# An attention and expert kernel: three of a group's four products with the values are issued one or two steps earlier

## The chip, the cores and the metric

The kernel runs on one core of one Trainium2 chip. The metric is the device time of one execution in microseconds (us). The program is the same from run to run; the inputs are fixed by a seed.

## What is computed

Eight sequences of 512 tokens, 128 wide, go through one transformer layer:

```
q = rope(x @ wq);  k = rope((x @ w_down) @ wk_up);  v = (x @ w_down) @ wv_up      # 16 heads of 8
scores = q k^T / sqrt(8);  a key's page of 32 may not lie behind the query's page
x = layernorm(x + softmax(scores) v @ wo)
n = rmsnorm(x) * norm_weight
p = sigmoid(n @ router);  the best 2 of 8 experts, weights divided by their sum
x = layernorm(x + relu(n @ sw1 + sb1) @ sw2 + sb2 + sum over the 2 of relu(n @ ew1 + eb1) @ ew2 + eb2)
```

## The kernel before

Every engine runs the same list of steps, `for step in range(FIRST, LAST)`, and each emits in a step what falls due there. So the place of a piece of work in the step list is its place in the queue of its engine, and each engine takes its queue strictly in order. TensorE (PE) makes all matrix products, VectorE (DVE) the row maxima of the scores and most small work, ScalarE (ACT) the exponentials, GpSimd (POOL) the rotary sums, the norms and the scatters to the experts, SyncE (SP) most DMAs.

**Groups and places.** A group is 4 heads of one sequence; there are 32 (`GROUPS`), four to a batch (a batch is one sequence, b = 0 to 7). Each group has ten slots of 512 columns and takes ten steps, two slots to every even step. At a step, group M has its scores made for the row maxima (`max_scores`, line 643), and a group three or four before it, X, has them made a second time, transposed, for the exponentials (`exp_scores`, line 623). `sx` (0 to 9) is the place of the step within group X; the maxima stand at the slot sx + 4 (modulo 10) of their group. The bounding positions of the text are these places sx. At an even place TensorE issues, in this order: the maxima's scores of two slots (line 660), the exponentials' scores of two slots (line 638), then, in some places, a product with the values (`pv`, line 678), then whatever else is due.

**Banks.** The maxima's scores go to two pairs of PSUM banks in turn (`D_PAIRS`), and VectorE frees a pair with one reduction over 1024 columns (lines 1071, 1073, 1076). The exponentials' scores go to three banks in turn (`A_BANKS`), and ScalarE frees each with one exponential of 512 columns (line 867), which writes one of 14 buffers of `probs`. The projections, the turned heads, the product with wo and the ranks take their turn in the pairs; the maxima's transposes, the values, the turned attention, the turned xn and the router take theirs in the three banks.

**Products with the values.** For a group, `pv(G, kt)` multiplies the quarter kt of the keys with the values, for 4 heads side by side in four column strips of the array, in float32. Quarter 0 covers 512 queries, quarter 1 384, quarter 2 256, quarter 3 128. All go to one bank, `PV_BANK`; each waits for the exponentials that it reads:

```
pe.wait_ge(*done("exp", G * SLOTS + {0: GH, 1: 2 * GH, 3: 2 * GH, 2: SLOTS}[kt] - 1))
if kt == 0:
    pe.wait_ge(s_outT, G // 2)
```

Quarter 0 is issued at place 9 of its own group. Quarters 1, 3 and 2 are issued in the next group, at places 2, 3 and 6 (line 718). After the quarter 2 of every second group ScalarE copies the bank to `outT` (line 874, after the exponentials of place 6), and the next quarter 0 waits for that copy.

**Other work in TensorE's queue**, all of it behind the line of the products with the values in the same step:
- the values of a batch (line 738, 8 matmuls), at place 0, in seven of the groups after the first
- the turn of the finished heads (line 767), at places 0 and 1, in six groups; VectorE's reciprocal and scaling (lines 1128, 1132) wait for it and stand in VectorE's queue between the maxima of places 0 and 2
- the turn of xn (line 792), at place 1, in five groups
- the transposes of the maxima (line 729), at place 2, in every second group; ScalarE copies them out (line 879), and SP stores and reloads them into the operands of a later batch half, whose exponentials' scores wait for that
- the projections for q (line 754), at place 4, and for k, at place 7; VectorE's rotary product (line 1108) waits for each
- the turn of the attention (line 776), at place 5, the product with wo (line 784) and the router (line 800), at place 8; VectorE's sum at line 1152 waits for the product with wo

After the last group (step END) the feed-forward part follows: 39 tiles of 256 rows for the routed experts and 16 pairs for the shared one, with hidden layer (lines 691 to 693) and output (line 702) on TensorE.

Of the kernel before, what the change touches and what calls it, by code (L numbers as in the profile page):

```python
# [45 lines left out]
def build(nc, x, xT_in, wq2, w_downT, wkv_up, wo, norm_weight, router_wT, sw1, sw2, sb2, b1T_in,  # L46
# [158 lines left out]
    with ctx:  # L205
# [419 lines left out]
        def tensor_program():  # L625
# [40 lines left out]
            def pv(G, kt):  # L666
                b, g = divmod(G, NG)
                a, second = divmod(g, 2)
# [3 lines that stand above are left out]
                    pe.wait_ge(*done("values", b))  # L672
                at = {0: (0, 0), 1: (GH, 0), 3: (GH, 3 * P)}
                for i in range(GH):
                    width = T - kt * P
                    s, c = (2 * GH + 1 - i % 2, 2 * P * (i // 2)) if kt == 2 else (at[kt][0] + (i ^ 1), at[kt][1])
                    window = GH * VW * second + VW * i
                    ins = mm(psum[VW * i:VW * (i + 1), PV_BANK, kt * P:T],  # L678
                             v_aug[b % 2][:, 2 * kt + a, window:window + VW],
                             probs[:, probs_at(G, s), c:c + width], start=(kt == 0 and not second),  # L680
                             stop=(kt == 2 and second == 1), skip_group_check=True, tile_position=(0, VW * i))
                ins.then_inc(s_pv, 1)
# [23 lines left out]
            for step in range(FIRST, LAST):  # L706
# [8 lines left out]
                        exp_scores(X, sx + 1, i)  # L715
                if sx == 9 and 0 <= X < GROUPS:
                    pv(X, 0)
                for kt, at in ((1, 2), (3, 3), (2, 6)):
                    if sx == (at if X < GROUPS else 0) and 1 <= X <= GROUPS:
                        pv(X - 1, kt)  # L720

# [36 lines left out]
                for c in range(2):  # L758
                    for b in finishing(f"heads{c}", step):
# [4 lines left out]
                        for j in range(2):  # L764
                            at = (2 * c + j) * P
# [709 lines left out]

        sync_program()
        tensor_program()
        scalar_program()
        vector_program()
# [90 lines left out]
```

## Time and profile before

| | us |
|---|---|
| runs | 598.02, 598.50, 601.92 |
| median | 598.5 |
| profiled execution | 596.9 |
| its span, first to last instruction | 595.6 |
| mean granted TensorE clock in it | 0.942 |

A row of the timeline gives start and duration in us, the engine, the line of the kernel, the operation, what it writes and reads with their sizes, and in brackets how long the engine sat idle before it and what ended that. PE is TensorE's matmuls, PEld its weight loads. Ends of matmuls are modelled. In the chain of waits each piece has its start, its share of the chain in us and what it is. Lines refer to the kernel before.

### The profile page before, as it was taken

The page shows a single profiled execution, that of the slowest core. Times are in us where ns is not written, and L with a number is a line of the kernel's source. Part 1 is how long each engine was busy: PE and PEld are TensorE (multiplying, and loading weights), DVE is VectorE, ACT ScalarE, POOL GpSimd, SP SyncE. Part 2 cuts the span into 40 slices and gives each one's busy share as a digit, 9 for nine tenths or more (in the row PEclk, how much of TensorE's full clock was granted, in tenths as well). Part 3 has the DMA queues.
Part 4 walks back from the last instruction along what each step waited for, and adds up shares of the span by engine and source line. Part 5 has one row for each costly group of instructions (what it writes and reads, how often), then busy time and mean ns, then how long its engine had stood idle before and what let it go on. Part 6 is the DMA issues. An engine that isn't in the chain of part 4 may idle for free.

```text
span 595.6 us, 12214 instructions
## 1 busy us (share of the span) xinstructions
PE 480.0 (81%) x4180; PEld 315.1 (53%) x4180; DVE 441.9 (74%) x1104; ACT 333.2 (56%) x718; POOL 289.9 (49%) x315
## 2 busy tenths in 40 slices
PE   6155898899698797896775877988778899989993
PEld 2021233335244343342331425988778899989993
DVE  2388778888998999989596755758855478888285
ACT  1002576776667676666565676635433465545586
POOL 5322203542576475564608173243356546666485
PEclk9766899999999999999899899997989899999998
DMA  5666355513344143334501511221231222221293
GB/s 128 154 157 92 91 130 121 112 52 96 81 106 106 35 110 93 93 92 102 173 5 55 145 32 41 72 66 56 82 110 52 76 59 71 73 72 56 81 287 94
DMA packets 50880, 55.22 MB, mean 93 GB/s; under 512 B 7634, under 2 KB 44258, under 8 KB 49474
## 3 DMA queue, kind: packets, MB, share of 16 engines
q1 hardware_dynamic: 45394, 43.69, 29.7%
q0 software_dynamic: 4544, 9.45, 5.1%
q10 hardware_dynamic: 880, 1.31, 1.0%
q8 instruction: 33, 0.54, 0.4%
q14 instruction: 29, 0.24, 0.1%
HBM read 34.98 MB, written 19.44 MB: 91 GB/s over the span
## 4 chain that ended last, share of the span: by engine, by line
PE 39%; DVE 29%; issue 12%; ACT 6%; DMA 5%; POOL 4%; another core or an unknown queue 2%; DVEq 2%; SPq 1%; ACTq 0%; POOLq 0%
PE psum L702 10%; DVE mx L1073 6%; PE psum L754 5%; PE psum L678 5%; DVE mx L1071 5%; ACT probs L867 3%; PE psum L660 3%; PE psum L638 3%; PE psum L692 3%; PE psum L693 3%; PE psum L691 3%; POOL xs_dram L1451 2%; DVE mx L1076 2%; DVE both L1108 1%
## 5 line engine op out<-in xcount | busy, mean ns | idle before, releaser
L867 ACT ACTIVATE probs<-psum 128x512 f32<-128x512 f32 x320 | 172.5, 597 | 93.7 <-PE psum L638 86.2
L1443 POOL DMA_INDIRECT ys_dram<-y_out,y_row x78 | 75.9, 973 | 73.0 <-DVE y_out L1320 58.7
L854 ACT ACTIVATE g_f<-psum,b1T 128x256 f32<-128x256 f32 x220 | 86.9, 477 | 36.9 <-PE psum L693 28.3
L678 PE MATMUL psum<-probs,v_aug 128*32 128x512 f32 (+3 forms) x1024 | 94.1, 453 | 3.1 <-ACT outT L874 3.0
L1451 POOL DMA_INDIRECT xs_dram<-xn,row_of x64 | 63.6, 993 | 61.5 <-DVE xn L1269 36.8
L1071 DVE TENSOR_REDUCE mx<-psum 128x2 f32<-128x1024 f32 x64 | 77.4, 1216 | 20.5 <-PE psum L660 20.4
L1073 DVE TENSOR_REDUCE mx<-psum 128x8 f32<-128x1024 f32 x64 | 77.2, 1217 | 12.6 <-PE psum L660 10.2
L702 PE MATMUL psum<-w_cur,g_f 128*128 128x128 f32 x624 | 81.0, 282 | 4.5 <-issue 4.3
L702 PEld LDWEIGHTS psum<-w_cur,g_f 128*128 128x128 f32 x624 | 77.0, 199 | 5.0 <-issue 4.9
L660 PE MATMUL psum<-recycled 63*128 63x512 bf16 (+3 forms) x320 | 41.8, 325 | 32.4 <-DMA recycled<-scr_qk 12.7
L1383 POOL TENSOR_TENSOR both<-both 128x512 f32<-128x512 f32 x15 | 19.0, 1269 | 82.1 <-DVE both L1108 82.0
L660 PEld LDWEIGHTS psum<-recycled 63*128 63x128 bf16 x320 | 11.0, 96 | 74.2 <-issue 27.9
L638 PE MATMUL psum<-recycled 63*128 63x512 bf16 (+3 forms) x320 | 45.5, 306 | 4.9 <-ACT probs L867 3.3
L691 PE MATMUL psum<-x_hi,w_cur 128*128 128x256 f32 x156 | 48.6, 311 | 0.0
L949 ACT ACTIVATE x_hi<-psum 128x256 fp32r<-128x256 f32 x39 | 15.0, 385 | 59.3 <-PE psum L825 40.5
L1295 DVE CAST w_cur<-w_split 128x1024 fp32r x39 | 30.0, 769 | 22.6 <-PE psum L693 14.1
L693 PE MATMUL psum<-x_hi,w_cur 128*128 128x256 f32 x156 | 45.4, 291 | 0.0
L692 PE MATMUL psum<-x_lo,w_cur 128*128 128x256 f32 x156 | 45.3, 291 | 0.0
L1076 DVE TENSOR_REDUCE mx<-psum 128x4 f32<-128x1024 f32 x32 | 38.9, 1217 | 3.2 <-PE psum L660 3.2
L678 PEld LDWEIGHTS psum<-probs,v_aug 128*32 128x32 f32 x1024 | 23.3, 109 | 30.2 <-issue 23.8
L660 PE MATMUL psum<-stack 63*128 63x384 bf16 (+2 forms) x192 | 24.3, 312 | 14.2 <-issue 4.6
L638 PE MATMUL psum<-stack 63*128 63x384 bf16 (+2 forms) x192 | 27.3, 302 | 8.4 <-ACT probs L867 5.0
(185 smaller groups left out, 945.0 us busy)
## 6 DMA issues: line engine op xcount, KB each, us to landing
scr_qk<-parts SPq DMA_DIRECT2D x15, 384.0 KB, 2.8
x_in<-xs_dram SPq DMA_DIRECT2D x39, 132.0 KB
recycled<-in_L_ffn_ew SPq DMA_DIRECT2D x16, 256.0 KB
recycled<-ys_dram SPq DMA_DIRECT2D x16, 256.0 KB, 5.1
recycled<-scr_qk SPq DMA_DIRECT2D x16, 192.0 KB
stack<-scr_qk SPq DMA_DIRECT2D x12, 192.0 KB
xT<-in_L_attn_xT SPq DMA_DIRECT2D x8, 256.0 KB, 5.9
x_tok<-in_L_attn_x SPq DMA_DIRECT2D x8, 256.0 KB, 2.8
```

Of the source, the lines that this page charges most:

```text
L638: ins = mm(bank_of(*key)[:, at:at + T - kt * P], k_stack[b % NSTACK][rows, j, kt * P:(kt + 1) * P], q_stack[b % NSTACK][rows, j, kt * P:T] ...
L660: ins = mm(bank[:, at:at + width], q_stack[b % NSTACK][rows, j, qt * P:(qt + 1) * P], k_stack[b % NSTACK][rows, j, 0:width], start=True, s ...
L678: ins = mm(psum[VW * i:VW * (i + 1), PV_BANK, kt * P:T], v_aug[b % 2][:, 2 * kt + a, window:window + VW], probs[:, probs_at(G, s), c:c + w ...
L691: mm(dst, w[:, 0, at], xh, start=True, stop=False)
L693: ins = mm(dst, w[:, 1, at], xh, start=False, stop=True)
L702: ins = mm(bank[:, j * P:(j + 1) * P], g_f[n % 2][:, t4, j * P:(j + 1) * P], w2[:, t4, :], start=(t4 == 0), stop=(t4 == HT - 1))
L854: ins = activate(g_f[n % 2][:, t4, :], psum[:, (2 * n + k) % 4, c * FT:(c + 1) * FT], ACT.Relu, bias=bias(t4))
L867: activate(probs[:, n % NPROB, :], bank_of("exp", n), ACT.Exp, scale=SCALE).then_inc(s_a_done, 1)
L1071: ins = v.tensor_reduce(mx[b % 2][:, h:h + 2, 6], pair, AXIS_X, ALU.max)
L1073: ins = v.tensor_reduce(mx[b % 2][:, h:h + 2, 0:4], pair.rearrange("p s (a k) -> p s a k", k=P), AXIS_X, ALU.max)
L1443: g.indirect_dma_start(ys_dram, bass.IndirectOffsetOnAxis(y_row[u % NBUF][:, j:j + 1], 0), y_out[u % NBUF][:, j, :], None).then_inc(s_ys[u ...
L1451: g.indirect_dma_start(xs_dram, bass.IndirectOffsetOnAxis(row_of[:, k, b * QT + j:b * QT + j + 1], 0), xn[b % 2][:, j, :], None).then_inc( ...
```

## The change

Quarter 1 of the keys is issued at place 0 of the next group in place of 2, quarter 3 at place 2 in place of 3, quarter 2 at place 4 in place of 6. Quarter 0 stays at place 9 of its own group. For the last group all three stay in one step behind the scores, in the same order. No instruction is added or taken away, and no wait is written differently. ScalarE's copy to `outT` stays at place 6.

```diff
--- before.py
+++ after.py
@@ -715,7 +715,7 @@
                         exp_scores(X, sx + 1, i)
                 if sx == 9 and 0 <= X < GROUPS:
                     pv(X, 0)
-                for kt, at in ((1, 2), (3, 3), (2, 6)):
+                for kt, at in ((1, 0), (3, 2), (2, 4)):
                     if sx == (at if X < GROUPS else 0) and 1 <= X <= GROUPS:
                         pv(X - 1, kt)
```

## Rows read from the trace of the kernel before

**Rows 1.** The profile page: busy time of each engine; granted TensorE clock in 40 slices.
```profile
PE 480.0 (81%) x4180; PEld 315.1 (53%) x4180; DVE 441.9 (74%) x1104; ACT 333.2 (56%) x718; POOL 289.9 (49%) x315
...
PEclk9766899999999999999899899997989899999998
```

**Rows 2.** Stretches: us; busy PE, PEld, DVE, ACT, POOL; clock; DMA share; GB/s.
```profile
198.53:237.79 39.26, 32.78 (x321) 14.52 (x321) 36.14 (x68) 26.61 (x52) 24.00 (x26) 1.00 0.34 86
331.20:361.40 30.20, 23.09 (x224) 9.73 (x227) 18.39 (x74) 21.20 (x43) 12.09 (x15) 0.94 0.23 71
361.40:595.60 234.20, 204.41 (x1691) 198.31 (x1690) 156.91 (x579) 121.37 (x308) 124.87 (x132) 0.95 0.30 85
```

**Rows 3.** All waits of VectorE in 198.53 to 237.79: us, times, longest.
```profile
DVE mx L1073 <- PE psum L660: 0.9, 2, 0.6
DVE mx L1071 <- PE psum L660: 0.8, 2, 0.6
DVE both L1108 <- PE psum L754: 0.7, 1, 0.7
```

**Rows 4.** The chain of waits: the four products with the values, start and us.
```profile
209.94 0.57 PE psum L678 x8
...
217.23 0.78 PE psum L678 x8
...
218.16 0.28 PE psum L678 x6
...
223.51 0.99 PE psum L678 x8
```

**Rows 5.** The timeline, 198 to 211: the projections and the turn of xn.
```profile
198.53 1.96 PE L754 MATMUL psum<-xT,wq_sb 128*128 128x512 f32 x4 [1.40 <-DVE mx L1073]
...
205.42 0.66 PE L792 MATMUL psum<-ident,xn 128*128 128x128 f32 x4
...
209.33 0.39 PE L660 MATMUL psum<-recycled 63*128 63x512 bf16 x2 [0.73 <-DVE mx L1073]
...
210.46 0.30 PEld L754 LDWEIGHTS psum<-xT,wkv_sb 128*128 128x128 f32 x2 [0.43 <-DVE mx L1076]
```

**Rows 6.** The timeline, 215 to 217: the turn of the heads and VectorE around it.
```profile
215.33 1.23 DVE L1073 TENSOR_REDUCE mx<-psum 128x8 f32<-128x1024 f32 x1 [0.30 <-PE psum L660]
...
215.44 1.09 PE L767 MATMUL psum<-ident,outT 128*128 128x128 f32 x8
...
216.57 0.56 DVE L1128 RECIPROCAL rsum<-psum 128x64 f32<-128x64 f32 x1
```

**Rows 7.** The timeline, 218 to 226: what follows, up to the values.
```profile
218.81 0.59 ACT L879 ACTIVATE mT<-psum 24x512 bf16<-24x512 bf16 x1 [0.46 <-PE psum L729]
...
220.47 1.23 DVE L1071 TENSOR_REDUCE mx<-psum 128x2 f32<-128x1024 f32 x1 [0.28 <-PE psum L660]
...
222.25 1.23 DVE L1071 TENSOR_REDUCE mx<-psum 128x2 f32<-128x1024 f32 x1 [0.55 <-PE psum L660]
...
224.87 1.23 DVE L1073 TENSOR_REDUCE mx<-psum 128x8 f32<-128x1024 f32 x1 [0.63 <-PE psum L660]
...
224.98 1.16 PE L738 MATMUL psum<-wkv_sb,xT 128*128 128x128 f32 x8
...
226.02 0.86 DVE L1162 BATCH_NORM_STATS2 stats<-x_tok 128x6 f32<-128x128 f32 x4
```

**Rows 8.** The timeline, 233.96: scores in a group without extra work.
```profile
233.97 0.39 PE L660 MATMUL psum<-recycled 63*128 63x384 bf16 x4 [1.11 <-DVE mx L1071]
```

**Rows 9.** The timeline, 76 and 130 to 133: two places of the early part.
```profile
76.53 1.22 DVE L1073 TENSOR_REDUCE mx<-psum 128x8 f32<-128x1024 f32 x1 [1.38 <-PE psum L660]
...
130.56 1.23 DVE L1076 TENSOR_REDUCE mx<-psum 128x4 f32<-128x1024 f32 x1 [0.81 <-PE psum L660]
...
132.37 0.30 PEld L754 LDWEIGHTS psum<-xT,wkv_sb 128*128 128x128 f32 x2 [0.41 <-issue]
```

**Rows 10.** The waits, whole span: weight loads of the products with the values.
```profile
PEld psum L678 <- issue: 23.8, 107, 0.5
```

## The prediction

> **What bounds the kernel now.** I read the page first. No engine is full over the span: TensorE 81%, VectorE 74%, ScalarE 56%, and the clock is mostly granted in full [rows 1]. An average over unlike stages says little, so the next view is the busy time by stretch. The change touches only the attention, which ends near 361 us; in the feed-forward part that follows TensorE is busy 204.4 of 234.2 us, and nothing there is moved [rows 2]. Inside the attention, one full batch takes 39.26 us. VectorE is busy 36.14 us of that and TensorE 32.78: there VectorE is the bound. From 331 to 361 us the maxima are over, VectorE is busy 18.39 of 30.20 us, and TensorE (23.09) and ScalarE (21.20) hand work to each other.
>
> The third view is the list of VectorE's waits in the full batch: 0.9 + 0.8 + 0.7 = 2.4 us in five waits, all for TensorE [rows 3]. This is the most that a better order on TensorE can give back in such a batch, and a wait added there costs in full. The last views are the chain of waits and the timeline. They show where the five waits stand: 0.68 behind a projection (the one wait on line 1108), 0.30 at place 0 ahead of the turned heads [rows 6], then 0.28, 0.55 and 0.63 in the group of the heads, at places 6, 8 and 0 [rows 7].
>
> **What is moved, and its size.** From the chain, where nothing is counted twice, quarter 1 takes 0.78 us, quarter 3 0.28, quarter 2 0.57, and quarter 0, which stays, 0.99 [rows 4]. Nothing is added, so TensorE's total stays and only the order counts. No new wait arises either: a score product of place 0 has already waited until one of three ScalarE banks came free, and with it until the exponentials that quarter 1 and 3 read were done; the same holds for quarter 2 at place 4. ScalarE's copy to outT stays at its place, so quarter 0 behind it is held as before. No DMA is issued by the moved code; the DMAs behind the transposes of the maxima are counted below.
>
> What the move does: whatever stands in TensorE's queue between the new and the old place comes later by the duration of the piece that was put ahead of it, and what stands behind the old place comes no later. So I go through the places.
>
> **Places with cover.** In a group with no other work, the scores of place 2 wait 1.11 us for VectorE [rows 8]. Quarter 1 (0.78) fits into that wait: no cost and no gain. Quarter 2 at place 4 now stands ahead of the projection for q. TensorE waits 1.40 us there for VectorE to free the pair [rows 5], and 0.57 fits in. If that cover were gone, the projection and VectorE's wait of 0.68 behind it would grow by up to 0.57. The projection for k, at place 7, loses quarter 2 from in front of it. In the full batch its weight load is released by a reduction (0.43, from VectorE) [rows 5], so the 0.57 buys nothing there. The turn of xn comes 0.78 later. Its place is followed by more VectorE work than elsewhere, TensorE then waits 0.73 for a reduction [rows 5], and all delayed pieces are behind the old quarters 1 and 3 again by then. I take 0.
>
> **The turned heads (six groups): a loss.** The reduction of place 0 ends at 215.33 + 1.23 = 216.56 us, the turn at 215.44 + 1.09 = 216.53, and VectorE's reciprocal starts at 216.57 [rows 6]. There is no slack. With quarter 1 ahead, the turn ends at 217.31 and VectorE stands for 0.78 us.
>
> **The rest of that group: most is given back.** The later waits of 0.28 and 0.55 us [rows 7] arise because ScalarE and TensorE are late, not VectorE. That chain runs over the transposes of the maxima, ScalarE's copy at 218.81, the exponentials, and TensorE's scores at places 6 and 8. In the new order the transposes have heads later by 0.78 and quarter 1 earlier by 0.78, which cancel, and quarter 3 (0.28) ahead of them. ScalarE had waited 0.46 there, so its copy comes 0 to 0.28 late. VectorE's 0.78 is therefore swallowed by 0.28 + 0.55 = 0.83 of waits that it had anyway. Further, quarter 2 has left the way between place 6 and the product with wo: 0.57 - 0.28 = 0.29 is gained at the wait of 0.63 (224.87). I take -0.3 at that point.
>
> **The values (seven groups): a smaller loss.** They stand at place 0 of the next group, 224.98 + 1.16 = 226.14, and the scores after them (0.39 [rows 8]) end at 226.5. VectorE is then busy with the statistics until 226.02 + 0.86 = 226.88 [rows 7], so 0.38 of the 0.78 is covered and 0.4 is lost. After that VectorE is the bound until the next projection. One full batch: 0.78 - 0.83 (held at 0) - 0.3 + 0.4 = +0.1 us. Bounds: -0.3, if all is swallowed and the values are covered, and 0.78 + 0.4 = +1.2, if nothing is given back.
>
> **Elsewhere.** (a) Three such full batches between 159 and 277 us: +0.3. (b) In the batch before them, the reduction that frees the pair for the projection for k ends at 130.56 + 1.23 = 131.79, and its weight load starts at 132.37, behind quarter 2 [rows 9]. Here 0.57 is gained, and with the +0.1 of a full batch that makes -0.5. (c) In the two batches before 122 us the values have no cover (VectorE waited 1.38 us at 76.53 already [rows 9]); 0.78 is lost and about half swallowed by later waits, +0.4 each; 0.28 on the transposes, whose store and reload the chain follows there, and -0.57 once for a projection; one turn of heads is swallowed as in the full batch. Sum +0.5. (d) From 277 to 331 us one more turn of heads and one more group with values: 0.78 + 0.4, less about 0.4 of waits: +0.8. (e) From 331 to 361 us TensorE and ScalarE alternate, and the quarters are spread more evenly over the exponentials. Quarter 2 can stand in a wait in place of behind it: about one half of 0.57, -0.3. The sum is 0.3 - 0.5 + 0.5 + 0.8 - 0.3 = +0.8 us.
>
> The profiled execution took 596.9 us (1.3 of that lies outside its span and does not change), so 597.7. It lay 1.6 below the median of the runs shown, so against that median the forecast is 598.5 + 0.8 = **599.3 us**.
>
> **One price that no row isolates** is the split itself: quarters 1 and 3 stood side by side in every second group, and now stand alone in all 31 groups that follow another one. Below, a lone block could cost nothing (the chain shows 0.78 and 0.28 with the transposes between them, back to back with the scores [rows 4]). Above, each block's first weight load stands for 23.8 / 107 = 0.22 us before it starts [rows 10], and 31 more would be 6.8 us. I take the value near nothing, because the chain, which is nearest to the case, has no gap there; the upper end becomes a rival. The Trainium skill, TensorEngine Tiling (Array Packing), section Tiling Modes, says that a change of the tiling mode drains the engine; the scores use half the rows and the quarters strips of columns, so by it every lone block would pay a drain at both ends. That rule speaks against this change, and by it the sum would be nearer to the upper end.
>
> **Rivals.** *Slower, because nothing is given back.* Mechanism: VectorE's stop of 0.78 at the turned heads stays, and the waits of 0.28, 0.55 and 0.63 behind it merely move along, since ScalarE's exponentials start later too. For: VectorE is 92% busy in the batch, so a stop is hard to make good. Against: ScalarE is busy only 26.6 of 39.3 us there [rows 2]. Price: six turns of 0.78 and seven groups of values at 0.4, 4.7 + 2.8 = 7.5, so 606.0 us. It decides from the point where the reduction at place 8 of a heads group comes more than 0.5 us later than before, counted from the reduction at place 0. With no cover at all, also for the turns of xn, 18 x 0.78 = 14.0 and 612.5. *Slower by the lone blocks:* 598.5 + 6.8 = 605.3 us, seen as idle TensorE around quarter 3. *Faster, the even spread wins:* the waits of 0.28, 0.55 and 0.63 vanish in every one of eight batches and the heads' stop hides in another wait: 8 x 1.46 = 11.7, so 586.8 us. For it speaks that the heaviest pair of places (quarters 1 and 3 together, 1.06) is relieved; against it, that the heads follow VectorE's reduction without slack. *No effect at all* (every move covered) would be 598.5 and lies inside the forecast.
>
> **How the numbers follow.** I give the forecast 0.81, with its own range from 596 to 603.5 us (the terms at their lower and middle bounds, and a spread of some us that the three runs show). Nothing given back has 0.09, the lone blocks 0.06, the even spread 0.04. About 1% (6 us) is what a measurement of this kernel can tell from no change. Slower by over 1% holds the two slower rivals and a little of the forecast's upper side, 0.17; faster by over 1% holds the even spread and a little more, 0.05; within 1% is 0.78. The range reaches up to the two slower rivals, and leaves out the fast rival and what lies above 606: 596 to 606.
>
> **What would show it.** Right: the reciprocal at line 1128 waits about 0.8 us for the turn at line 767 in the heads groups; the waits of line 1071 for TensorE in the full batch fall from 0.8 us towards 0; the reduction after the values waits about 0.4; the full batch stays within 0.5 us of 39.26; the feed-forward stretch keeps its 234 us. Wrong: a full batch longer by a microsecond or more, TensorE idle ahead of or behind a lone quarter 3, or ScalarE's exponentials of place 4 and 6 held up by quarter 2 in front of the scores of place 6.

## The result, and the profile after

| | before | after |
|---|---|---|
| median of 10 runs, us | 598.26 | 605.87 |
| lowest to highest | 594.34 to 603.67 | 602.65 to 606.92 |
| profiled execution, us | 596.9 | 606.38 |
| its span, us | 595.6 | 605.1 |
| granted clock | 0.942 | 0.927 |

The ratio is 1.0123 [1.0091, 1.0156]: 7.4 us slower, which is more than the 1% that a measurement of this kernel can tell from no change. The forecast was 599.3, with a range from 596 to 606: the result lies just inside its upper edge. Of the kernel e2_q2 below only the times are used, since its profile fell on a disturbed execution.

The page of the kernel after: busy time of TensorE, and the granted clock in 40 slices.

```profile
PE 494.9 (82%) x4180; PEld 313.3 (52%) x4180; DVE 441.6 (73%) x1104; ACT 333.7 (55%) x718; POOL 290.1 (48%) x315
...
PEclk9756899899999999899979799997998999999997
```

The same 4180 matmuls take 14.9 us longer than in [rows 1]; VectorE's work is the same. More matmuls ran at half clock: the clock row has five sevens where it had two. The stretches of the page's middle, from one projection for q to the next (columns as in [rows 2]), and two stretches of 3.4 us:

```profile
163.48:203.55 40.07, 33.88 (x321) 14.13 (x321) 35.91 (x68) 26.56 (x52) 24.11 (x26) 1.00 0.37 91
203.55:244.36 40.81, 35.61 (x321) 14.41 (x321) 36.26 (x68) 26.50 (x52) 23.98 (x26) 0.96 0.33 83
244.36:285.40 41.04, 35.42 (x320) 14.41 (x320) 35.45 (x67) 25.96 (x51) 23.98 (x26) 0.96 0.33 81
...
209.10:212.50 3.40, 3.40 (x23) 0.69 (x16) 3.32 (x8) 1.21 (x4) 2.92 (x3) 0.51 0.00 0
113.60:117.00 3.40, 3.40 (x25) 2.21 (x22) 0.80 (x1) 1.25 (x3) 0.00 (x0) 0.50 0.70 159
```

The second batch is the one of [rows 2]: 40.81 us against 39.26. VectorE's waits in it, to be held against [rows 3]:

```profile
DVE mx L1073 <- PE psum L660: 1.6, 4, 0.6
DVE rsum L1128 <- PE psum L767: 1.0, 1, 1.0
DVE both L1108 <- PE psum L754: 0.7, 1, 0.7
DVE mx L1071 <- PE psum L660: 0.5, 2, 0.3
DVE x_tok L1152 <- PE psum L784: 0.2, 1, 0.2
```

They sum to 4.0 us in place of 2.4, and the difference of 1.6 is the batch's growth. The reciprocal's wait (1.0) is new, the maxima's waits did not vanish. Where the rest of the attention grew shows when each reduction of VectorE is held against the same one of before. The growth of that delay, by stretch (times of before), beside the forecast's terms:

| stretch | forecast | measured |
|---|---|---|
| to 122 us (c) | +0.5 | +3.8, of which 3.6 in one step at 112 |
| 122 to 159, the batch before the full ones (b) | -0.5 | +0.55 |
| three full batches (a) | +0.3 | +0.67, +1.55, +2.45 |
| 277 to 331 (d) | +0.8 | +1.7, of which 1.3 at 331 |
| 331 to the last product with the values (e) | -0.3 | -0.6 |
| feed-forward | 0 | -0.6 |
| sum | +0.8 | +9.5 |

The two profiled executions lie 9.5 us apart, the medians 7.6: the profile of before lies 1.4 below its median, that of after 0.5 above. The timeline of the kernel after, at the places that the steps below rest on (columns as in [rows 5]):

```profile
101.14 2.27 SPq L565 DMA_DIRECT2D recycled<-scr_qk  x6
...
104.79 0.29 SPq L546 DMA_DIRECT2D scr_m<-mT  x1
...
109.27 1.47 SPq L550 DMA_DIRECT2D stack<-scr_m  x2
...
112.44 0.39 PE L638 MATMUL psum<-stack 63*128 63x512 bf16 x2 [2.32 <-DMA stack<-scr_m]
...
113.54 2.08 PE L738 MATMUL psum<-wkv_sb,xT 128*128 128x128 f32 x8
...
116.20 1.23 DVE L1073 TENSOR_REDUCE mx<-psum 128x8 f32<-128x1024 f32 x1 [4.04 <-PE psum L660]
...
203.55 1.96 PE L754 MATMUL psum<-xT,wq_sb 128*128 128x512 f32 x4 [0.84 <-DVE mx L1073]
...
210.87 1.51 PE L678 MATMUL psum<-probs,v_aug 128*32 128x384 f32 x8
...
223.24 0.56 DVE L1128 RECIPROCAL rsum<-psum 128x64 f32<-128x64 f32 x1 [0.99 <-PE psum L767]
...
228.19 1.22 DVE L1071 TENSOR_REDUCE mx<-psum 128x2 f32<-128x1024 f32 x1
...
230.50 0.11 PEld L660 LDWEIGHTS psum<-recycled 63*128 63x128 bf16 x4 [0.84 <-DVE x_tok L1152]
...
230.94 1.23 DVE L1073 TENSOR_REDUCE mx<-psum 128x8 f32<-128x1024 f32 x1 [0.63 <-PE psum L660]
231.04 0.16 PEld L678 LDWEIGHTS psum<-probs,v_aug 128*32 128x32 f32 x8 [0.26 <-issue]
231.04 0.85 PE L678 MATMUL psum<-probs,v_aug 128*32 128x384 f32 x8
...
231.82 1.16 PE L738 MATMUL psum<-wkv_sb,xT 128*128 128x128 f32 x8
...
233.35 1.22 DVE L1073 TENSOR_REDUCE mx<-psum 128x8 f32<-128x1024 f32 x1 [0.41 <-PE psum L660]
...
272.59 0.39 PE L638 MATMUL psum<-recycled 63*128 63x512 bf16 x2 [0.85 <-DMA recycled<-scr_m]
...
275.21 1.23 DVE L1073 TENSOR_REDUCE mx<-psum 128x8 f32<-128x1024 f32 x1 [1.43 <-PE psum L660]
```

Three kinds of loss are to be seen here. First, quarter 1 (231.04) and the values (231.82) stand ahead of the scores, and the reduction at 233.35 waits 0.41 where it waited for nothing. Second, where the exponentials' scores themselves wait for the reload of the maxima (2.32 at 112, 0.85 at 272), quarter 1, the values and the next scores all queue behind that wait: 4.04 and 1.43 at the reduction. Third, half-clock stretches: quarter 1 takes 1.51 at 210.87, 0.85 at 231.04; the values take 2.08 at 113.54, 1.16 at 231.82.

### The profile page after: what moved, and what is told of

Read it like the earlier page. It is cut to its first block, busy times and chain, and to the rows that moved or that the text cites. A ratio compares the mean times of both kernels' runs of the same rounds, so it can differ in the third digit from the quotient of the medians.

```text
span 605.1 us, 12214 instructions
## 1 busy us (share of the span) xinstructions
PE 494.9 (82%) x4180; PEld 313.3 (52%) x4180; DVE 441.6 (73%) x1104; ACT 333.7 (55%) x718; POOL 290.1 (48%) x315
## 4 chain that ended last, share of the span: by engine, by line
PE 42%; DVE 25%; issue 11%; ACT 6%; DMA 6%; POOL 3%; another core or an unknown queue 3%; DVEq 2%; SPq 1%; ACTq 0%; POOLq 0%
PE psum L702 10%; PE psum L678 6%; PE psum L754 5%; DVE mx L1073 4%; DVE mx L1071 4%; PE psum L638 4%; PE psum L660 3%; ACT probs L867 3%; PE psum L691 3%; PE psum L692 3%; PE psum L693 3%; DMA scr_m<-mT 2%; POOL xs_dram L1451 2%; DVE mx L1076 2%
## 5 line engine op out<-in xcount | busy, mean ns | idle before, releaser
L678 PE MATMUL psum<-probs,v_aug 128*32 128x512 f32 (+3 forms) x1024 | 99.3, 463 | 3.6 <-ACT outT L874 3.5
L660 PE MATMUL psum<-recycled 63*128 63x512 bf16 (+3 forms) x320 | 43.5, 332 | 30.7 <-DMA recycled<-scr_qk 10.4
L638 PE MATMUL psum<-recycled 63*128 63x512 bf16 (+3 forms) x320 | 48.1, 311 | 4.6 <-ACT probs L867 2.3
L678 PEld LDWEIGHTS psum<-probs,v_aug 128*32 128x32 f32 x1024 | 20.8, 110 | 33.9 <-issue 26.9
L660 PE MATMUL psum<-stack 63*128 63x384 bf16 (+2 forms) x192 | 25.5, 321 | 13.2 <-DVE attn L1132 4.9
L638 PE MATMUL psum<-stack 63*128 63x384 bf16 (+2 forms) x192 | 29.5, 310 | 6.8 <-DMA stack<-scr_m 4.1
```

The lines of the kernel that those rows point to most:

```text
L638: ins = mm(bank_of(*key)[:, at:at + T - kt * P], k_stack[b % NSTACK][rows, j, kt * P:(kt + 1) * P], q_stack[b % NSTACK][rows, j, kt * P:T] ...
L660: ins = mm(bank[:, at:at + width], q_stack[b % NSTACK][rows, j, qt * P:(qt + 1) * P], k_stack[b % NSTACK][rows, j, 0:width], start=True, s ...
L678: ins = mm(psum[VW * i:VW * (i + 1), PV_BANK, kt * P:T], v_aug[b % 2][:, 2 * kt + a, window:window + VW], probs[:, probs_at(G, s), c:c + w ...
```

## The experiments

The letters of the expectations: D, quarter 1 delays the work of other kinds (heads, values, xn) that it is put ahead of; V, quarter 1 costs where TensorE has no pause between the scores of place 0 and those of place 2, in the groups with the values above all; C, half-clock stretches; L, each lone block costs. Ratios are to the kernel before on the same chip.

| kernel | what moves | ratio [95%] | half clock, 120 to 284 us of its trace |
|---|---|---|---|
| after | quarters 1, 3, 2, all groups | 1.0123 [1.0091, 1.0156] | at 209, 250 |
| e1_q1 | quarter 1 | 1.0161 [1.0123, 1.0198] | at 160, 283 |
| e2_q2 | quarter 2 | 1.0018 [0.9988, 1.0047] | not used |
| e3_q3 | quarter 3 | 1.0016 [0.998, 1.0051] | none |
| e4_behind | all three, behind the step's other work | 1.0221 [1.0182, 1.0259] | at 160 |
| e5_values | quarter 1, values groups | 1.0056 [1.0029, 1.0082] | none |
| e6_heads | quarter 1, heads groups | 1.0013 [0.9987, 1.004] | none |
| e7_xn | quarter 1, groups of the turn of xn | 0.9987 [0.9961, 1.0013] | none |
| e8_plain | quarter 1, groups without such work | 1.0033 [1.0, 1.0066] | at 159, 200, 241, 282 |
| e9_newplain | all three, groups without such work | 1.0006 [0.9984, 1.0028] | at 203, 282 |
| e10_notplain | all three, all but these | 1.012 [1.0099, 1.0141] | none |
| e11_valback | as after, quarter 1 at place 2 in values groups | 1.0075 [1.005, 1.0099] | at 167, 208 |
| e12_xnonly | all three, groups of the turn of xn | 0.9979 [0.9957, 1.0002] | none |

**One quarter alone.** e1_q1, e2_q2 and e3_q3 keep two of the three old places:

```diff
-                for kt, at in ((1, 2), (3, 3), (2, 6)):
+                for kt, at in ((1, 0), (3, 3), (2, 6)):
...
+                for kt, at in ((1, 2), (3, 3), (2, 4)):
...
+                for kt, at in ((1, 2), (3, 2), (2, 6)):
```

> Only quarter 1 is moved (place 0; quarters 3 and 2 stay at 3 and 6). Theory D (whatever stands behind quarter 1 at places 0 and 1 comes later: turned heads, values, turned xn): most of the changed kernel's +7.4 us is here, +4 to +7 us; in the trace the values' groups lose about 0.5 us each and the heads' groups stop VectorE 0.8 to 1 us. Theory C (the loss comes from new stretches at half the granted clock, opened by taking quarter 2 out of places 6 to 8): 0 to +2 us and no new stretch at half clock around the groups with the ranks. Theory L (every lone block of products with the values costs about 0.2 us): quarters 1 and 3 are parted here too, so +6 us, with idle TensorE ahead of quarter 3.

> Only quarter 2 is moved (place 4; quarters 1 and 3 stay at 2 and 3). Theory D: -2 to 0 us (it fits into TensorE's wait ahead of the projection for q, and gives 0.57 us where the projection for k is not released by VectorE). Theory C: +2 to +4 us, with half the granted clock in the groups with the ranks, as near 209 and 250 us in the changed kernel. Theory L: 0, the number of blocks is the same.

> Only quarter 3 is moved (place 2, so side by side with quarter 1 and ahead of the transposes of the maxima). All three theories expect about nothing: D 0 to +0.5 us (transposes 0.28 us later in every second group), C 0, L 0 to -0.5 us (one block fewer in every second group).

Quarter 1 alone costs all of it, 9.6 us, more than any of the three theories had. Quarter 2 and quarter 3 alone are within their intervals of no change. What quarter 2 gains is seen in the kernel after, where the delay of VectorE falls by 0.64 at place 8 of the heads group in each full batch.

**Behind the other work.** e4_behind moves the loop to the end of the step's attention work, with places 1, 2 and 4:

```diff
-                for kt, at in ((1, 2), (3, 3), (2, 6)):
-                    if sx == (at if X < GROUPS else 0) and 1 <= X <= GROUPS:
-                        pv(X - 1, kt)
...
+                for kt, at in ((1, 1), (3, 2), (2, 4)):
+                    if sx == (at if X < GROUPS else 0) and 1 <= X <= GROUPS:
+                        pv(X - 1, kt)
```

> The three quarters are as spread as in the changed kernel, but stand behind all other work of their step: quarter 1 at place 1 behind values, heads and xn, quarter 3 at place 2 behind the transposes, quarter 2 at place 4 behind the projection for q. Theory D: the loss of heads and values is gone, -1 to +1.5 us against the kernel before. Theory C: quarter 2 is out of places 6 to 8 here too, so +2 to +4 us with half-clock stretches. Theory L: as many lone blocks as in the changed kernel, so +6 us.

It is slower still, 13 us, which none of the three theories had, so D falls as it was put. Its profiled run is the quickest of its six, 4.3 us below their median; what the others lose is not seen. The timeline of e4_behind at the values (TensorE's and VectorE's rows):

```profile
229.93 1.16 PE L735 MATMUL psum<-wkv_sb,xT 128*128 128x128 f32 x8
...
231.02 0.85 PE L678 MATMUL psum<-probs,v_aug 128*32 128x384 f32 x8
...
231.80 0.39 PE L660 MATMUL psum<-recycled 63*128 63x384 bf16 x4
...
232.24 1.22 DVE L1073 TENSOR_REDUCE mx<-psum 128x8 f32<-128x1024 f32 x1 [0.41 <-PE psum L660]
```

Values first, quarter 1 second, and the reduction waits the same 0.41. What counts is that both stand ahead of the scores of place 2, in whatever order.

**Quarter 1 by kind of group.** Four kernels move it in one kind alone (c = 2, 1, 0, 3 for e5 to e8):

```diff
                 for kt, at in ((1, 2), (3, 3), (2, 6)):
+                    if kt == 1 and X % 4 == c:
+                        at = 0
```

> Quarter 1 at place 0 only in the groups X = 2, 6, ..., 30 (those with the values at place 0, whose scores of place 0 also wait for the reload of the maxima). Theory V (the 0.78 us count where TensorE works without a pause from the scores of place 0 to those of place 2, the values above all): more than half of the +9.6 us of quarter 1 alone, +4 to +6 us. Theory C (stretches at half the granted clock): +0 to +2 us, whatever the class. Theory L (a price for each lone block): eight of 31 groups, so a quarter, +2 to +3 us.

> Quarter 1 at place 0 only in the groups X = 1, 5, ..., 29 (the turned heads at places 0 and 1 in six of them). Theory V: VectorE stops 0.78 us in each of six, and 0.4 to 0.8 us of it is swallowed at places 6 and 8: +1 to +2.5 us. Theory C: 0 to +2 us. Theory L: a quarter, +2 to +3 us.

> Quarter 1 at place 0 only in the groups X = 4, 8, ..., 28 (the turn of xn at place 1 in five of them; the scores of place 0 wait for the reload of the maxima's first half). Theory V: 0 to +1 us, as VectorE has more work there. Theory C: 0 to +2 us. Theory L: seven of 31, +2 us.

> Quarter 1 at place 0 only in the groups X = 3, 7, ..., 31 (no other work at places 0 and 1). Theory V: it stands in TensorE's wait for VectorE ahead of the scores of place 2, so 0 us, -0.5 to +0.5. Theory C: TensorE then has its pause later, in front of and behind the projection for q; a stretch at half clock near 160 us, as with quarter 1 alone, so +2 us or more. Theory L: a quarter, +2 to +3 us.

The values groups lose 3.4 us, clear of no change, though less than the 4 to 6 that V forecast. Heads (+0.8) and xn (-0.8) are not told from no change. The groups without other work, for which the prediction saw no cost, come out at +2.0, with no change just at the edge of the interval, as C has it; the trace shows where it can go. The timeline of e8_plain at the projection for q, whose lines are 2 higher than in the kernel before:

```profile
158.89 3.50 PE L756 MATMUL psum<-xT,wq_sb 128*128 128x512 f32 x4 [1.41 <-DVE mx L1075]
...
162.43 1.23 DVE L1110 TENSOR_TENSOR both<-psum,rope_sb 128x1024 f32<-128x1024 f32 x1 [2.23 <-PE psum L756]
```

The projection takes 3.50 in place of 1.96 [rows 5], and VectorE waits 2.23 in place of 0.68. The stretch of it:

```profile
159.20:162.60 3.40, 3.40 (x6) 0.81 (x6) 1.17 (x2) 0.00 (x0) 0.00 (x0) 0.50 0.27 83
```

The clock is at half, 1.2 GHz, for the length of the projection, and so it is at all three projections for q of the full batches. The delay of VectorE grows by 1.55, 1.57 and 1.48 there. That is 4.6 us where the times have 2.0, and the twelve runs lie between 600.2 and 607.3, so other executions may have fewer such stretches. In the traces of e1_q1 and e4_behind, whose projections for q have neither quarter 1 nor quarter 2 close ahead of them either, one of the three has it, the first. (The stretch at 282 lies at no projection and delays next to nothing.)

**The new order in part of the groups.** e9, e10 and e12 choose the places by group, e11 puts quarter 1 back:

```diff
-                for kt, at in ((1, 2), (3, 3), (2, 6)):
+                for kt, at in (((1, 0), (3, 2), (2, 4)) if X % 4 == 3 else ((1, 2), (3, 3), (2, 6))):
...
+                for kt, at in (((1, 0), (3, 2), (2, 4)) if X % 4 != 3 else ((1, 2), (3, 3), (2, 6))):
...
+                for kt, at in ((1, 2 if X % 4 == 2 else 0), (3, 2), (2, 4)):
...
+                for kt, at in (((1, 0), (3, 2), (2, 4)) if X % 4 == 0 else ((1, 2), (3, 3), (2, 6))):
```

> Only the groups without heads, values or the turn of xn (every fourth) take the new places 0, 2, 4; the others keep 2, 3, 6. With quarter 1 alone moved in these groups (kernel e8_plain) each of the last four batches had a stretch at half the granted clock at the projection for q (159.2, 200.1, 241.1, 282.0) that put the next reduction 1.5 us back, and the time was 2.0 us longer. Here quarter 2 stands ahead of that projection and fills its wait. Theory C (a half-clock stretch follows where quarter 1 leaves TensorE sparse between place 2 and the projection): no half-clock stretch at 159, 200, 241; the time is that of before within 1 us, or, if the stretch only comes later in the batch (as at 209.1 and 250.1 in the kernel after), 1.5 to 3 us more. Theory V (the loss sits in the order of quarter 1 against the scores, whatever the clock): the same 2 us as in e8_plain, with no half-clock stretch.

> The kernel after, but the groups without other work keep the old places 2, 3, 6. Theory C: the half-clock stretches at 209.1 and 250.1 of the kernel after are gone, and with them 0.7 and 0.8 us each; the time is 1 to 2 us below that of the kernel after, 4.5 to 6.5 above before. Theory V (all of the loss is in the groups with values and heads): the time of the kernel after within 1 us, some 7 us above before.

> The kernel after, with quarter 1 back at place 2 in the groups that have the values at place 0. Theory V: e5_values, which moved quarter 1 in these groups alone, was 3.4 us slower, so this kernel is 3 to 4 us faster than the kernel after (about 4 above before): the waits of the reduction behind the values (0.49 in each full batch) go, and the steps of the delay at 112 and 266 us (3.6 and 1.5 in the kernel after) fall to what the reload of the maxima alone makes of them. Theory C alone: no more than 1 us faster than the kernel after, the half-clock stretches stay.

> The new places 0, 2, 4 only in the first group of each batch, which has the turn of xn and the projection for k; the other groups keep 2, 3, 6. Quarter 1 alone moved there (e7_xn) was 0.8 us faster, inside its interval; quarter 2 out of the way of the projection for k gave 0.53 and 0.56 us at 99.7 and 135.5 in the kernel after. Theory of places (each place is gained or lost by its own cover): 1 to 2 us faster than before, no half-clock stretch. Rival (quarter 2 at place 4 takes the cover of something else, or a half-clock stretch opens at the projection): no difference, or up to 2 us slower.

e9_newplain: the stretches at the projections of 159, 200 and 241 are gone, as C has it, and quarter 2 in front of them is the main difference from e8_plain; the time is that of before (+0.4 us). One stretch comes later, at 203; the 1.5 to 3 us that C wanted for that case are not seen. e10_notplain: no half-clock stretch is left in these batches, yet the time is that of the kernel after, as V has it. Its windows, from projection to projection:

```profile
166.10:206.14 40.04, 33.65 (x320) 14.18 (x321) 35.91 (x68) 26.74 (x52) 24.14 (x26) 1.00 0.39 91
206.14:246.12 39.98, 34.04 (x320) 14.15 (x321) 36.00 (x68) 26.54 (x52) 24.06 (x26) 1.00 0.33 84
```

The second of them is 0.83 us shorter than in the kernel after (40.81), and in the one behind it the delay of VectorE grows by 0.93 less. So the stretches cost where they stand what C said, but the times don't show it, and why is open; the profiled execution of e10_notplain, the slowest of its six, lost 5.6 us at 112 in place of 3.6.

e11_valback gets 2.9 us of the 7.4 back, near the 3 to 4 of V and more than C alone allows. Its timeline at the values:

```profile
229.94 1.16 PE L738 MATMUL psum<-wkv_sb,xT 128*128 128x128 f32 x8
...
231.57 1.07 PE L678 MATMUL psum<-probs,v_aug 128*32 128x384 f32 x16
...
231.75 1.21 DVE L1073 TENSOR_REDUCE mx<-psum 128x8 f32<-128x1024 f32 x1
```

Quarters 1 and 3 stand behind the scores again, and the reduction has no wait. At 266 the step of the delay falls from 1.5 to 0.8. e12_xnonly came out lowest of all, 1.3 us below before; its interval reaches to no change, so it is not called faster. The gain is where the forecast had one: at the projection for k the delay of VectorE falls by 0.53 at 99.7 and 0.56 at 135.5, and in e7_xn, without quarter 2, it falls at neither.

**The step at 112 us.** It was read from the traces; a kernel that moves these transfers apart was not tried. SyncE issues six pieces of the operands, then stores the maxima, waits for the store, and reloads. In the kernel before:

```profile
99.76 2.28 SPq L565 DMA_DIRECT2D recycled<-scr_qk  x6
...
104.36 0.29 SPq L546 DMA_DIRECT2D scr_m<-mT  x1
...
107.19 1.47 SPq L550 DMA_DIRECT2D stack<-scr_m  x2
...
110.38 0.39 PE L638 MATMUL psum<-stack 63*128 63x512 bf16 x2 [0.61 <-DMA stack<-scr_m]
```

From pieces to store there are 4.60 us, from store to reload 2.83. In the kernel after these are 3.65 and 4.48, and the scores wait 2.32. Over thirteen traces (all but that of e2_q2) the two go together: in six kernels with 4.56 to 5.51 us to the store the reload follows it by 2.67 to 3.15; in seven with 3.65 to 4.39 by 3.46 to 5.48, in no strict order among these. The DMA packets that the traces record show what the store waits for. The pieces and the store use one DMA queue; the last packet of the pieces ends at 106.16 us before and 107.67 after, the last of the store at 106.28 and 108.30, and the reload is issued 0.91 and 0.97 later. In each of the thirteen the store's last packet ends behind the pieces' last, by 0.09 to 1.47 us. The Trainium skill, DMA: Bandwidth & Descriptors, section Queues, rings and completion order, says that an engine takes the descriptors of one ring in their order; these thirteen traces agree with it, by the ends of those packets. What the late reload costs is again read from these traces: in the four whose scores waited longest for it (1.75 to 3.38 us: after, e7_xn, e10_notplain, e11_valback) a half-clock stretch follows the wait, and VectorE has lost 2.6 to 5.6 us ten microseconds later; in the other eight changed kernels (0.57 to 1.59 us) there is none, and the loss is 0.0 to 1.3. Two of the four (e7_xn, 2.6, and e11_valback, 3.0) don't have quarter 1 ahead of the values there, so the step does not need it; the two that have it lost the most (3.5 and 5.6), and their scores waited longest, too.

## Why the prediction missed

The result lies in the range, but by luck and not by the account. The forecast had a change of +0.8 us; 7.4 was measured. The range reached up to 606 for the sake of two rivals, and neither happened as it was put.

**The step that failed first** is the sum for a full batch, +0.1. In the full batch without a half-clock stretch the delay of VectorE grows by 0.86 at the heads, falls by 0.11 and 0.64 behind them, and grows by 0.12 at the sum of line 1152 and by 0.49 behind the values: 0.67 with some small drift. The terms that were wrong are the 0.83 given back and above all the -0.3. **The steps that failed by most** are the early part (+0.5, measured 3.8), where the store and reload of the maxima had only 0.28, and two things that had no term: the clock, which cost 0.7 and 0.8 us in two full batches, and the values' group at 266 whose scores wait for the reload (1.5). By the prediction's own marks, two of the three full batches grew by more than a microsecond, which it had named as a sign of being wrong.

- *The turned heads, 0.78:* right in size. The reciprocal waits 0.78, 0.99 and 0.93 in the three full batches, as the mark of the prediction had it (about 0.8).
- *Most is given back, 0.83:* 0.64 came back at place 8 in each full batch, where line 1071 no longer waits (228.19 in the rows of after), and it is quarter 2's doing. In e6_heads, without quarter 2, 0.38 came back at place 6 and 0.06 to 0.18 at place 8.
- *-0.3 at the wait of 0.63:* wrong. The wait stayed 0.63, and VectorE's sum ahead of it came 0.12 later. The rows of after show why. The scores ahead of that reduction wait 0.84 for VectorE's own sum at line 1152, which frees their pair, and the reduction waits 0.63 for these scores. This is a round trip from VectorE over TensorE and back; a shorter queue on TensorE does not shorten it. That the wait ended at TensorE did not make TensorE the late one.
- *The values, 0.4:* right in size, 0.49 in the full batches where the reload was in time, also in e5_values alone. Missed was the place where the scores ahead of them wait for the reload: at 266 it was 1.5, and 0.8 in e5_values.
- *The projection for q:* right. TensorE's wait went from 1.40 to 0.84, which is quarter 2's 0.57, and VectorE's 0.68 stayed. *The projection for k, -0.57:* right, 0.53 and 0.56. *The batch from 122 to 159, -0.5:* the 0.56 came, but the heads cost a net 0.5 there and the values 0.49, so it was +0.55.
- *Places with cover, no cost in groups without other work:* right for the wait of VectorE, wrong for the clock. The prediction had no term and no rival for it, although [rows 1] show that the clock falls in this kernel. Ahead of the stretch at 209.1 TensorE was busy 3.96 us of 6.1, ahead of the same place before 4.54; the difference is the size of quarter 2, which had gone from there. At e8_plain's projections that share is no lower than before (3.35 of 6.00 against 3.22), so what lets the clock fall there is left open.
- *The early part, +0.5:* the largest miss, 3.8. "No DMA is issued by the moved code" was true and the wrong question: the moved code shifts when the store of the maxima meets other transfers. The pieces were 1.4 us late; VectorE had made up 1.0 in a wait at 95 us and 0.53 at the projection for k, so the store was only 0.4 late and came to within 3.65 us of them. Of the 3.6, 1.7 is the longer wait for the reload (2.32 against 0.61). Behind it stand quarter 1 in front of the values and the half-clock stretch; their shares are not told apart.
- *277 to 331, +0.8:* 1.7, of which 1.28 is a chain that the prediction did not follow. At 331 the router's product stands behind quarter 1, ScalarE's gate and weight scaling (line 936) wait for it, and VectorE's line 1274 waits 2.09 for that in place of 0.81:

```profile
341.22 0.75 DVE L1274 SCALAR_TENSOR_TENSOR w_shared<-recycled,nw_col,w_shared 128x512 fp32r<-128x512 f32 x1 [2.09 <-ACT w_shared L936]
```

- *331 to the end:* -0.6 against -0.3, right in sign. *The feed-forward part*, held at 234 us by the forecast, is 0.6 shorter.

**The rivals.** *Nothing given back* had named 606.0, within 0.2 us of the result, but not its way: by its own mark the reduction at place 8 of a heads group should come over 0.5 later, counted from place 0, and in the batch of [rows 2] it came 0.24 later (5.70 to 5.94). *Lone blocks* had its count wrong: in half of the groups the transposes already parted quarters 1 and 3, so 16 blocks came apart and not 31, which at 0.22 each is 3.5 us and 602.0. It falls as well. e7_xn parts seven of them, 1.5 us at that price, and came out at -0.8, between -2.3 and +0.8. e3_q3 joins 15, which should give back 3.3 us, and came out at +1.0, between -1.2 and +3.0. The Trainium skill, TensorEngine Tiling (Array Packing), section Tiling Modes, says that a change of the mode drains the engine; in these two runs no price of 0.22 us a block shows for it. *The even spread* did not happen.

**What stays open.** The parts do not add up to the whole: quarter 1's four kinds sum to 5.4 us where e1_q1 has 9.6, on another chip, and each of these five numbers has an interval of 1.6 to 2.3 us to either side. The distance from pieces to store at 112 and the half-clock stretches differ from trace to trace, and each trace is one execution; no run separates them. What sets the clock to half is not shown.

## What to carry to other kernels

In a queue that is taken in order, ask of a moved block what critical consumer stands between its new and its old place, and count the whole pile ahead of that consumer, other work included; if the head of the pile waits for a transfer, price it with the pile behind. A wait is worth shortening only if its releaser was late on its own account: follow it one step further before booking a gain. A change that only reorders can still shift DMAs and bring stretches at half clock, so the clock and the next collision of transfers belong among the rivals. A measured time inside the stated range does not confirm the account that led to it.

## What was not expected of the hardware

A stretch of 3.4 us at half the granted clock came and went with the place of one or two blocks of about 0.6 to 0.9 us: it stands at three projections of three in the trace of e8_plain, and at none of these in those of before and e9_newplain, and each time VectorE's product behind the projection came 1.5 us later. A store of 24 KB, issued 3.65 to 4.39 us behind the first of six larger pieces in the same DMA queue, took 3.46 to 5.48 us to the reload that waits for it, and 2.67 to 3.15 when issued 4.56 us or more behind.
